# Full attention by products of its weights, both batches in one instruction order, and the next attention's norms and transposes in that order

**Trace summary.** How to read it: one execution, slowest core, us unless ns; L and a number is a source line. 1 busy time by engine, 2 the same in 40 slices (tenths; PEclk the granted TensorE clock), 3 DMA queues, 4 the chain that set the end, 5 groups by cost and what they waited for, 6 DMA issues and landing times. The chain is left out here.

```text
span 2725.7 us, 34445 instructions
## 1 busy us (share of the span) xinstructions
PE 2422.0 (89%) x12334; PEld 1805.0 (66%) x12334; DVE 1428.0 (52%) x2528; ACT 1131.9 (42%) x1920; POOL 1135.4 (42%) x666
## 2 busy tenths in 40 slices
PE   6959999968999949969994799999999999968997
PEld 2349999946777638848862567776677776734554
DVE  6568888772222235434426575555555555453332
ACT  3557777621111124324421446455464554531221
POOL 0449999602333204322422454444444445303443
PEclk8969999989999969989986899999999999988999
DMA  6282351255112120000002000000000000036222
GB/s 236 86 318 56 132 233 63 86 163 186 32 32 33 27 95 1 1 1 1 1 1 88 1 12 20 9 12 8 13 20 9 12 8 18 15 102 190 45 45 61
DMA packets 107469, 168.22 MB, mean 62 GB/s; under 512 B 30468, under 2 KB 76166, under 8 KB 105096
## 3 DMA queue, kind: packets, MB, share of 16 engines
q1 hardware_dynamic: 92328, 145.22, 15.2%
q0 software_dynamic: 14976, 20.78, 4.6%
HBM read 115.81 MB, written 52.32 MB: 62 GB/s over the span
## 5 line engine op out<-in xcount | busy, mean ns | idle before, releaser
L670 POOL TENSOR_TENSOR mb_dbx<-mb_ud,mb_bb 128x1024 f32<-128x1024 f32 x128 | 302.0, 2363 | 58.1 <-DVE mb_h L528 42.4
L528 DVE TENSOR_TENSOR_SCAN mb_h<-ps,mb_dbx 128x1024 f32<-128x1024 f32 x128 | 292.2, 2289 | 49.5 <-ACT ps L640 42.2
L2079 PE MATMUL ps<-a_eT,a_v 128*128 128x512 f32 x576 | 298.3, 600 | 1.3 <-ACT a_eT L1960 1.3
L1908 POOL TENSOR_TENSOR a_e<-a_e,a_rc 128x1024 f32<-128x1024 f32 (+5 forms) x144 | 187.9, 1310 | 266.1 <-DVE a_rc L1826 265.7
L1836 DVE TENSOR_REDUCE a_mx<-ps 128x1 f32<-128x1024 f32 (+7 forms) x256 | 192.8, 753 | 199.8 <-PE ps L2060 199.4
L968 POOL DMA_INDIRECT e_acc<-e_hid,e_ids x78 | 123.6, 1585 | 371.4 <-DVE e_hid L1264 364.0
L1960 ACT ACTIVATE a_eT<-ps 128x512 f32<-128x512 f32 x288 | 171.1, 594 | 250.1 <-PE ps L2069 249.3
L772 PE MATMUL ps<-mb_dg,mb_hts 128*128 128x128 f32 x2048 | 251.9, 277 | 0.4
L772 PEld LDWEIGHTS ps<-mb_dg,mb_hts 128*128 128x128 f32 x2048 | 240.6, 193 | 1.9 <-issue 1.9
L1558 POOL TENSOR_TENSOR a_elo<-a_e,a_ehi 128x1024 fp32r<-128x1024 f32 x48 | 120.6, 2513 | 264.9 <-ACT a_ehi L1482 264.9
L2057 PE MATMUL ps<-a_kThi,a_qThi 128*128 128x512 f32 (+3 forms) x384 | 206.4, 537 | 21.6 <-DVE a_e L1869 9.8
(11 more groups left out here) (343 smaller groups left out, 5293.0 us busy)
## 6 DMA issues: line engine op xcount, KB each, us to landing
mb_bb<-mb_db_rows SPq DMA_DIRECT2D x16, 1024.0 KB, 12.8
mb_ddiag<-mb_dg SPq DMA_DIRECT2D x1, 8192.0 KB, 22.3
mb_dg<-mb_ddiag SPq DMA_DIRECT2D x8, 1024.0 KB, 14.4
e_wg<-in_g SPq DMA_DIRECT2D x8, 688.0 KB, 10.4
e_wu<-in_u SPq DMA_DIRECT2D x8, 688.0 KB, 11.1
e_wd<-in_d SPq DMA_DIRECT2D x8, 640.0 KB, 10.6
mb_dxa<-mb_bb SPq DMA_DIRECT2D x8, 512.0 KB, 2.6
mb_dz<-mb_xz SPq DMA_DIRECT2D x8, 512.0 KB, 2.9
```

What stands on the lines that cost most here:

```text
L528: dve.tensor_tensor_scan(h[:, at % 2, :], pair(at % 2), dbx[:, at % 2, :], 0.0, ALU.mult, ALU.add).then_inc(s_h, 1)
L670: pool.tensor_tensor(dbx[:, at % 2, :], ud[:, kk % 2, 0, :], bb[:, n, :], ALU.mult).then_inc(s_dbx, 1)
L1908: pool.tensor_tensor(probs(i, h), probs(i, h), rc[:, q:q + 1].to_broadcast([P, (i + 1) * P]), ALU.mult).then_inc(s["en"], 1)
L2079: mm = pe.matmul(ps[:, 6 + rows[u, i] % 2, :], v[:, j, :], eT[:, k % ER, :], start=(j == 0), stop=(j == i))
```

**Starting point.**

| | us |
|---|---|
| time before, median of 3 runs (lowest, highest) | 2725.68 (2723.99, 2726.79) |
| the profiled execution's own time | 2727.46 |
| its span | 2725.7 |
| TensorE busy with products | 2422.0 (89%) |
| VectorE, ScalarE, GpSimd busy | 1428.0, 1131.9, 1135.4 |
| granted TensorE clock, mean | 0.939 of full speed |
| first product of the full attention's projections starts | 993.7 |
| first product with the output weights, batch 0, starts | 1185.0 |
| first projection of the causal attention starts | 1471.9 |
| 986 to 1205 us: TensorE busy, granted clock | 202.71 of 219.00, 0.96 |
| 1205 to 1222 us: TensorE busy, granted clock | 4.25 of 17.00, 0.50 |
| 1222 to 1432 us: TensorE busy, granted clock | 204.23 of 210.00, 0.95 |
| 1432 to 1472 us: TensorE busy, granted clock | 7.45 of 40.00, 0.50 |

**Task.**

```python
h = _layernorm(x) * (1 + ca) + sa
x = x + ga * _L1_attn_ref(h, ...)
h = _layernorm(x) * (1 + cb) + sb          # goes into the causal attention

def _L1_attn_ref(x, Wq, Wk, Wv, fc_w, fc_b):
    Q = jnp.einsum('bne,hde->hbnd', x, Wq)
    K = jnp.einsum('bne,hde->hbnd', x, Wk)
    V = jnp.einsum('bne,hde->hbnd', x, Wv)
    scores = jnp.einsum('hbnd,hbmd->hbnm', Q, K) * scale
    w = jax.nn.softmax(scores, axis=2)
    attn = jnp.einsum('hbnm,hbmd->hbnd', w, V)
    mean = jnp.mean(attn, axis=0)
    return mean @ fc_w.T + fc_b
```

**Change tried.** Scores are computed as h (Wq^T Wk) h^T: six products of weights are made once, three for the scores and three that merge the value weights with the output weights and 1/3. The queries' projection and the output product with its bias disappear; the bias is multiplied by `ga` and added to x by GpSimd. The sum over values is made with the exponentials as the stationary side, so its result has rows of x on the partitions; it is 24 products of 256 columns. One list orders both batches; norms and modulation of batch 1, the residual of batch 0 and its two norms for the causal attention are chores between the blocks, and the transposes are units of the list. The head weights are loaded in the experts' stage of layer 0, and the first causal weights, cos, sin, norm weight and mask are loaded and split during the full attention. The residual of batch 1 becomes chores of the causal attention.

```diff
-def resume(nc, g, acc):
-            dve_rstd(dve, Own(dve, s_own), g.x, g.nrm, g, 1, False, s_x)
+def resume(nc, g, pre, acc):
+    with nc.Block() as block:
+        @block.sync
+        def _(sp):
+            for q in range(4):
+                sp.dma_start(g.x[:, 4 * q:4 * q + 4, :], acc[4 * q * P:(4 * q + 4) * P, :].rearrange("(j p) d -> p j d", p=P)).then_inc(pre.s_x[q], 16)
+                if q % 2 == 1:
+                    b = q // 2
+                    sp.dma_start(g.mod[:, b, :], g.mod_next[b:b + 1, :].to_broadcast([P, 6 * D])).then_inc(pre.s_mod[b], 16)
...
@@ moe @@
+            sp.wait_ge(s_rows, 16 * 3)
+            for dst, src, landed in ahead:
+                sp.dma_start(dst, src).then_inc(landed, 16)
             sp.wait_ge(s_add, 16 * S)
...
@@ attn1: order @@
-            todo = [("proj", 0, i) for i in range(PROJ)]
-            for h in range(AH):
-                for m in range(TB):
-                    todo.append(("score", h, m))
-                    if m == TB // 2 and h + 1 < AH:
-                        todo += [("proj", h + 1, i) for i in range(PROJ)]
+            todo += [("flip", 0, 0, 0), ("flip", 0, 0, 1)]
+            for p in range(4):
+                project(0, 0, p)
+            for b in range(B):
+                for h in range(AH):
+                    for m in range(TB):
+                        todo.append(("score", b, h, m))
+                        if h + 1 < AH and m in (2, 3, 5):
+                            project(b, h + 1, (2, 3, 5).index(m))
+                        if (b, h) != (0, 0) and m == 1:
+                            project(b, h, 3)
+                        if h + 1 == AH and 2 <= m < 4:
+                            if b + 1 < B:
+                                todo.append(("flip", b + 1, 0, m - 2))
+                        if h + 1 == AH and b + 1 < B and 4 <= m < 7:
+                            project(b + 1, 0, m - 4)
+                        if h + 1 == AH and b + 1 == B and m >= 6:
+                            todo.append(("flip", B, 0, m - 6))
+                        late.append((b, h, m))
+                        if len(late) > LAG:
+                            bhm = late.pop(0)
+                            todo.append(("sum", *bhm))
+                            if bhm == (0, AH - 1, TB - 1):
+                                todo.append(("evict", 0, 0, 0))
@@ attn1: load @@
+            sp.dma_start(fw, fc_w.rearrange("(k p) n -> p k n", p=P)).then_inc(s_fc, 16)
+            sp.dma_start(fbw, fc_b.to_broadcast([P, D])).then_inc(s_fc, 16)
+            sp.wait_ge(s_prod, 2 * AH)
+            for dst, src in (*head_columns(pre, wq, wk, wv, 0), (pre.cos, g.d["cos"]), (pre.sin, g.d["sin"]),
...
@@ attn1: TensorE @@
-                    pe.matmul(o, aT[:, k, j * P:(j + 1) * P], fw[:, k, :], start=(k == 0), stop=False)
-                    mm = pe.matmul(o, ones[:, :], fb[:, :], start=False, stop=True)
+            for n in range(2 * AH):
+                h = n // 2
+                if n == 1:
+                    pe.wait_ge(g.s_raw[2], 16 * KC)
+                    pe.wait_ge(s_fc, 32)
+                if n >= 4:
+                    pe.wait_ge(s_wf, n - 3)
+                for c in range(KC):
+                    for k in range(KC):
+                        left = raw[:, 1 if n % 2 == 0 else 2, k, h, c * P:(c + 1) * P]
+                        right = raw[:, 0, k, h, :] if n % 2 == 0 else fw[:, k, :]
+                        mm = pe.matmul(ps[:, product_bank(n), c * D:(c + 1) * D], left, right, start=(k == 0), stop=(k == KC - 1))
...
-                            mm = pe.matmul(ps[:, 4 + 2 * c + t, :], vh[x_][:, q, c * P:(c + 1) * P], eh[y_][:, q, t * 512:(t + 1) * 512],
-                                           start=(h == 0 and m == 0 and x_ == y_), stop=(h == AH - 1 and m == TB - 1 and x_ == LO))
+                    for c in range(TB):
+                        if first and b == 1 and c % 2 == 0:
+                            pe.wait_ge(s_acc, c // 2 + 1)
+                        for x_, y_ in THREE:
+                            mm = pe.matmul(ps[:, 4 + c // 2, (c % 2) * D:(c % 2 + 1) * D], eh[x_][:, r % (RING if x_ == HI else 2), c * P:(c + 1) * P], vh[y_][:, r % RING, :],
+                                           start=(first and c % 2 == 0 and x_ == y_), stop=(last and c % 2 == 1 and x_ == LO))
@@ attn1: VectorE @@
+            chores = {0: [lambda: stats1(0), lambda: stats1(1), lambda: norm.spread(1, False), lambda: fold(), lambda: norm.inverse(1, 2),
...
+                      1: [lambda: None, *[lambda q=q: residual(q) for q in range(4)], *[lambda q=q: norm.stats(x, 4 * q, 4) for q in range(2)],
...
+                          lambda: norm.inverse(0, 4), lambda: scaled(0), lambda: (scaled(1), small())]}
...
+                    if chores[b]:
+                        chores[b].pop(0)()
@@ attn1: GpSimd @@
+                    if r >= 2:
+                        pool.wait_ge(s_av, r - 1)
+                    pool.tensor_tensor(eh[LO][:, r % 2, :], e[:, r % 2, :], eh[HI][:, r % RING, :].bitcast(F32), ALU.subtract).then_inc(s_el, 1)
+                    if (b, h, i) in ((0, 0, 5), (0, 2, 3)):
...
+                        pool.tensor_tensor(x[:, half, :], x[:, half, :], over(gafb[:, h // 2, :], TB), ALU.add).then_inc(s_fold, 1)
@@ attn2 @@
-            stats(x, 0, TB)
-            spread_of(0, False)
-            inverse(0, 1)
-            centred(0, TB)
...
-            put("flip", 0, 0, 0)
-            put("flip", 0, 1, 0)
+            for q in range(TB // 2):
+                act.activation(flat(summed[:, 2 * q:2 * q + 2, :]), ps[:, 4 + q, :], ACT.Copy).then_inc(s["acc"], 1)
+                    c += [lambda q=q: residual(q) for q in range(4)]
```

More of the change, by code:

```diff
@@ L218, in _ @@
             dve.sem_inc(s_fit, 1)
-    g.norms += 1
-def resume(nc, g, acc):
[L225 to L249, removed]
-            dve_rstd(dve, Own(dve, s_own), g.x, g.nrm, g, 1, False, s_x)
     g.norms += 1
@@ L1283, in moe, with __init__, stats, spread @@
     return acc
-def attn1(nc, g, wq, wk, wv, fc_w, fc_b):
+WC = (REP + 2) * HD
+WPIECE, WPIECES = 256, WC // 256
+class Norm:
+    def __init__(self, dve, own, g, hs):
+        self.dve, self.own, self.g, self.hs = dve, own, g, hs
+    def stats(self, src, j0, n):
+        for j in range(j0, j0 + n):
+            self.own.mark(self.dve.bn_stats(self.g.nrm[0][:, j, :], src[:, j, :]))
+    def spread(self, b, rms):
+        dve, own = self.dve, self.own
+        st, mean, var, sd, rstd, t = self.g.nrm
+        c = slice(b * TB, (b + 1) * TB)
+        own.wait()
+        own(dve.tensor_tensor(mean[:, c], st[:, c, 1], st[:, c, 4], ALU.add))
+        own(dve.tensor_tensor(t[:, c], st[:, c, 1], st[:, c, 4], ALU.subtract))
+        own(dve.scalar_tensor_tensor(t[:, c], t[:, c], 0.25, t[:, c], ALU.mult, ALU.mult))
+        own(dve.tensor_tensor(var[:, c], st[:, c, 2], st[:, c, 5], ALU.add))
+        own(dve.scalar_tensor_tensor(var[:, c], var[:, c], 1.0 / D, t[:, c], ALU.mult, ALU.add))
+        own(dve.tensor_scalar(mean[:, c], mean[:, c], 0.5, None, ALU.mult))
+        if rms:
+            own(dve.tensor_tensor(t[:, c], mean[:, c], mean[:, c], ALU.mult))
+            own(dve.tensor_tensor(var[:, c], var[:, c], t[:, c], ALU.add))
+        dve.tensor_scalar(var[:, c], var[:, c], EPS, None, ALU.add).then_inc(self.g.s_var, 1)
+    def inverse(self, b, turn):
+        dve, own = self.dve, self.own
+        st, mean, var, sd, rstd, t = self.g.nrm
+        c = slice(b * TB, (b + 1) * TB)
+        dve.wait_ge(self.g.s_sd, self.g.norms + turn)
+        own(dve.reciprocal(rstd[:, c], sd[:, c]))
+        own(dve.tensor_tensor(t[:, c], var[:, c], rstd[:, c], ALU.mult))
+        own(dve.tensor_tensor(t[:, c], t[:, c], rstd[:, c], ALU.mult))
+        own(dve.tensor_scalar(t[:, c], t[:, c], -0.5, 1.5, ALU.mult, ALU.add))
+        own(dve.tensor_tensor(rstd[:, c], rstd[:, c], t[:, c], ALU.mult))
+    def centred(self, dst, x, j0, n):
+        mean, rstd = self.g.nrm[1], self.g.nrm[4]
+        for j in range(j0, j0 + n):
+            self.own.mark(self.dve.tensor_scalar(dst[:, j, :], x[:, j, :], mean[:, j:j + 1], rstd[:, j:j + 1], ALU.subtract, ALU.mult))
+    def modulated(self, dst, j0, n, which, op):
+        self.own.wait()
+        h = dst[:, j0:j0 + n, :]
+        ins = self.dve.tensor_tensor(h, h, over(self.g.mod[:, j0 // TB, which * D:(which + 1) * D], n), op)
+        self.own(ins)
+    def scaled(self, dst, j0, n, nwb):
+        rstd = self.g.nrm[4]
+        for j in range(n):
+            ins = self.dve.scalar_tensor_tensor(dst[:, j, :], self.hs[:, j0 + j, :], rstd[:, j0 + j:j0 + j + 1], nwb, ALU.mult, ALU.mult)
+        return ins
@@ new lines, in act_root, with head_weights, __init__ @@
+def act_root(act, g, b, turn):
+    c = slice(b * TB, (b + 1) * TB)
+    act.wait_ge(g.s_var, g.norms + turn)
+    act.activation(g.nrm[3][:, c], g.nrm[2][:, c], ACT.Sqrt).then_inc(g.s_sd, 1)
+def head_weights(g, wq, wk, wv):
```

(199 more changed lines are left out.)

455 lines of the change are left out of this document (160 added, 295 removed).

**After the run.** New time over old: 0.9582, so faster.

| | before | after |
|---|---|---|
| median, us (lowest, highest) | 2725.56 (2723.99, 2726.79) | 2610.79 (2608.71, 2615.94) |
| the profiled execution's own time | 2727.46 | 2608.71 |
| its span | 2725.7 | 2606.8 |
| TensorE busy | 2422.0 (89%) | 2358.8 (90%) |
| VectorE, ScalarE, GpSimd busy | 1428.0, 1131.9, 1135.4 | 1400.7, 1119.6, 1125.9 |

The ratio is 0.9582, 95% interval 0.9565 to 0.9599: 114.8 us less by the medians. The spans of the two profiled executions lie 118.9 us apart.

A forecast was written before the change was run, and what follows sets the result against it. TensorE was taken to bound the full attention. About 125 us removed plus 6 of refilling, less 17 added, plus 3 from a warmer start, gave about 117 us less: predicted 2609 us, range 2590 to 2636.

The forecast's parts named there:

- TensorE bounds the stage, and its cost is the number of its units: Full attention, 986 to 1205 us: TensorE busy 202.7 of 219 us; a query or key unit 2.72 us, a value unit 2.87.
- Queries' projection, 33 us: Full attention: two query units removed in each of six heads, 12 x 2.72 = 33 us less.
- Output product, its bias and the copies: End of each batch in the full attention: removing these saves about 15 us in each batch, 30 us.
- The turns, 62 us with slow starts, plus 6 of refilling: Between batches about 23 us, into the causal attention about 39, saved; some 6 more for refilling the pipeline for batch two.
- new transposes: Four transposes placed inside the stream of the full attention, adding 4 us.
- Narrow sums, 7 us more: Sum of a block as 24 narrow products for 12 wide: 2.87 for 2.73 us, 48 blocks, 7 us added.
- The rival, that a narrow product costs its shown 283 ns: Sums over values: 6.8 us a block, 196 us more than wide ones, time about 2797 us; slower given 0.03.
- The start stays near 993 us, warmer by 3 us.: Start of the full attention: products of weights run while x loads and is normed; start near 993 us, 3 us gained.
- Waits at the seams, 6 us: New seams (eviction of batch 0, last norms fetched just before their transposes): waits adding about 6 us.

**Why the prediction was right in its sum, and which two steps of it missed.**

The kernel became 114.8 us faster (ratio 0.9582, interval 0.9565 to 0.9599) where 117 us were forecast. The main cause is TensorE's time in the full attention: from the first projection there to the first projection of the causal attention the kernel took 478.2 us before and 351.5 after. Of these 126.7 us, 78 are the queries' projection and the output product, which are no longer made: the kernel before without them has a stage of 400.2 us. The rest is idle and slow time at the turns between batches and stages, which the new order fills, less what the new form adds. Before the stage, the start of the full attention became 11.4 us longer. Point by point:

- **TensorE bounds the stage, and its cost is the number of its units.** Right. In the changed kernel TensorE is busy in 173.6 of 176 and 159.4 of 163 us of it. With the narrow sums replaced by wide ones, and nothing else changed, the block's period fell from 5.61 to 5.44 us and the stage by 6.7 us.
- **Queries' projection, 33 us.** Right: the kernel before without output product has a stage of 435.0 us, and without the queries' projection too 400.2 us; the difference is 34.8.
- **Output product, its bias and the copies, "about 15 us in each batch".** This step missed in size: it was worth 43.2 us, measured by leaving it out of the kernel before (478.2 to 435.0 us). Batch 0 was read rightly, 15.7 us from the last sum to the last bias product. Batch 1 takes 26 us, because the granted clock there is 0.50 and a row block takes 3.15 us in place of 1.69. A second profile of the kernel before showed the same. The forecast took one batch for both where the window at the end of the stage, at a clock of 0.50, was already in view.
- **The turns, 62 us with slow starts, plus 6 of refilling.** Held within 3 us as a sum. The changed kernel with all chores and transposes put back behind the last block has a stage 37.2 us longer and a ratio of 0.9734 in place of 0.9582. Its turns are still shorter than the old ones: TensorE idles 6.5 us between the batches in place of 17.7, and 22.9 at the end in place of 30.1, together 18.4 less. By the books of the stage, 126.7 - 34.8 - 43.2 + 6.7 = 55.4 us are left for the turns net of the new transposes and waits, against 58 forecast (62 + 6 - 4 - 6). That remainder is a difference, but the two readings add up to it: 37.2 + 18.4 = 55.6. What shortened those turns, the missing output product and residual or the causal attention's weights loaded ahead, was not separated.
- **Narrow sums, 7 us more.** Right: 6.7. The rival, that a narrow product costs its shown 283 ns, would have been 196 us; the distances between copies told it apart beforehand. The Trainium skill's "TensorE: Matmul & The Clock Gate" gives in "Back-to-back issue gap", for a product taken by itself, a start-to-start time of N / 2.4 + 2.5 ns at the full clock, 109 ns for 256 columns and 216 for 512 (estimates from that page). By that rule the trace agrees in kind: 2.87 us for 24 and 2.72 for 12 are 120 and 227 ns, some 11 ns above each. For a stream in which weight loads and products alternate, as they do here, the same section has about 131 ns at 512 columns; the trace does not agree, and the 227 ns measured decide.
- **"The start stays near 993 us, warmer by 3 us."** This step missed. From the experts' last write to the first projection it was 38.8 us before and is 50.2 after, and the first projection still begins at half clock. The forecast had the products of weights run while x loads and is normed, and looked no further than TensorE and the loads. Two things were missing. The first is ScalarE's order: batch 0's square root stands behind the copies of four products of weights, and VectorE waits 11.06 us for it. With the root moved ahead of them this stretch is 42.9 us, 5 to 7 less than with the changed kernel's start. The second is a block of its own for the loads of x: TensorE's products and VectorE's statistics begin only when it has ended, 18.7 us after the experts' last write, where the statistics of the kernel before began after 12.9. In sum the statistics start 5.7 us later, the centring follows 6.5 us later than it did, and from there to the first projection it is 0.9 us less. No run changed the block, so its 5.7 us are read from the trace and not shown by an experiment. VectorE's centring and modulation, 7.3 us in the kernel before, take 9.8, and 13.5 with the root ahead, while GpSimd splits the weights at the same time.
- **Waits at the seams, 6 us.** About right: 3.6 us for the scaled rows, 1.9 for value rows and 0.3 at the next attention's first projection, 5.8 in all.
- **No term for batch 1's residual in the causal attention.** Left open. From the first projection of the causal attention to the end the kernel took 1253.8 us before and 1253.4 after, but on another chip three kernels of the new order took 1257.0 to 1259.3 us where one of the old order took 1249.9.

So the closeness of the sum owes something to chance. The output product gave some 13 us more than forecast and the start some 14 less. The other terms of the stage held within 3 us.

**What to carry to other kernels.**

A term that occurs twice is read at both places, with the granted clock beside it: the same products took 13.5 us in one batch and 24 in the other. Where preparation is moved beside other work, follow each small link of its chain through every engine's queue order; a root of 0.2 us behind unrelated copies cost 5 to 7 us of the start here. And price pipelined products by the distance of the events that close a unit, not by the duration shown for one.

**What the runs showed of the hardware that was not expected.**

TensorE's granted clock fell to 0.50 inside a dense run of products. In both batches the engine came from a long run of sums at full clock, stood idle for 2.10 us and began the output product; in batch 0 it kept 1.00 to its end 13.5 us later, in batch 1 it stood at 0.50 from between 1 and 2 us after the start, and the same products took 24.1 us. Two profiles of the kernel before agree, at 2727.5 and 2721.0 us. Why only the second one falls is open; no experiment was made on it. The Trainium skill's "TensorE: Matmul & The Clock Gate", Part 1, has a hardware monitor set the clock by how busy the array has lately been, with 1.2 and 2.4 GHz as its levels; both levels are what these windows show. In the kernel before, from 1413 to 1436 us in batch 1's output product, TensorE is busy in 22.66 of 23.00 us at a granted clock of 0.50, so the lower level can stand through a stretch that the profile counts as busy.

VectorE and GpSimd slow each other. With the square root moved ahead, the four modulations of 128x1024 on VectorE take 2.07 to 2.22 us each while GpSimd subtracts; in the changed kernel the same four take 1.23 each with GpSimd idle. GpSimd's subtractions of 128x512 go from 1.27 up to 2.25 us. TensorE and ScalarE work beside the slow four too, but inside the full attention, with TensorE busy and GpSimd idle, a modulation of this size takes 1.22 us. The Trainium skill's "GPSIMD Engine Reference", section 8, says that GpSimd shares its SBUF interfaces with VectorE and contends with instructions that have two SBUF inputs; the modulations are such, and the trace agrees.
